# A vision tower's layer: the combined weight of the global attention formed during the local attention

## The edit

The same steps are done in turns 3 to 8 of the local attention. VectorE centres the weights at the end of turn 3; TensorE forms the product in turn 4 and the transpose in turn 5, both in columns of bank 7 from 384 on, ahead of that turn's output projection; VectorE copies them out once that projection is ready; it takes the largest value at the end of turn 6, GpSimd reduces it over the partitions in its turn 7, and VectorE forms the three parts at the end of turn 8. At the end of the local attention only the clearing of the two buffers is left.

```diff
 # GpSimd, in the loop over turns
-            g.wait_ge(S["product_max_ready"], 1)
-            g.partition_all_reduce(sc[:, 1:2], sc[:, 0:1], 128, bass.bass_isa.ReduceOp.max).then_inc(S["product_max_ready"], 1)
+                if u == 7:
+                    g.wait_ge(S["product_max_ready"], 1)
+                    g.partition_all_reduce(sc[:, 1:2], sc[:, 0:1], 128, bass.bass_isa.ReduceOp.max).then_inc(S["product_max_ready"], 1)
 # TensorE, ahead of the output projection of unit d
                     t.wait_ge(S["win_out_t_copied"], d + 1)
+                    if d == 1:
+                        t.wait_ge(S["glob_weights_centred"], 3)
+                        t.matmul(bank[7][:, 384:512], wq2[:, :], wk2[:, :], start=True, stop=True).then_inc(S["glob_products_ready"], 1)
+                    elif d == 2:
+                        t.transpose(bank[7][:, 384:448], wv2[:, :], cs[0:64, C_ID:C_ID + 64]).then_inc(S["glob_products_ready"], 1)
 # TensorE, behind the loop
-            t.wait_ge(S["glob_weights_centred"], 3)
-            t.wait_ge(S["tokens_t_copied"], UNITS)
-            t.matmul(bank[2][:, 0:128], wq2[:, :], wk2[:, :], start=True, stop=True).then_inc(S["glob_products_ready"], 1)
-            t.transpose(bank[3][:, 0:64], wv2[:, :], cs[0:64, C_ID:C_ID + 64]).then_inc(S["glob_products_ready"], 1)
 # VectorE: the steps as functions (their instructions stood behind the loop before)
+            def centre_weights():
+                v.wait_ge(S["glob_weights_loaded"], NW2)
+                for wgt in (wq2, wk2, wv2):
+                    for hf in (1, 0):
+                        l = v.tensor_scalar(wgt[:, 64 * hf:64 * hf + 64], wgt[:, 64 * hf:64 * hf + 64], wgt[:, 63:64], None, ALU.subtract)
+                        if hf:
+                            ch(l)
+                    l.then_inc(S["glob_weights_centred"], 1)
+            def take_product(u):
+                if u == 1:
+                    v.wait_ge(S["glob_products_ready"], 1)
+                    ch(v.tensor_copy(an[:, :], bank[7][:, 384:512]))
+                elif u == 2:
+                    v.wait_ge(S["glob_products_ready"], 2)
+                    ch(v.tensor_copy(wvx[:, 0:64], bank[7][:, 384:448]))
+            def product_max():
+                ch(v.tensor_tensor(wvx[:, 64:66], cs[:, C_ID + 63:C_ID + 65], cs[:, C_ID + 127:C_ID + 129], ALU.add))
+                v.tensor_reduce(sc[:, 0:1], an[:, :], AX.X, ALU.max, apply_absolute_value=True).then_inc(S["product_max_ready"], 1)
+            def product_parts():
+                v.wait_ge(S["product_max_ready"], 2)
+                ch(v.tensor_scalar(sc[:, 1:2], sc[:, 1:2], 1e-30, None, ALU.max))
+                ch(v.reciprocal(sc[:, 2:3], sc[:, 1:2]))
+                ch(v.tensor_scalar(an[:, :], an[:, :], sc[:, 2:3], None, ALU.mult))
+                for j in range(3):
+                    v.tensor_copy(a3[:, j, :], an[:, :]).then_inc(S["product_part_ready"], 1)
+                    if j < 2:
+                        v.wait_ge(S["product_part_ready"], j + 1)
+                        ch(v.tensor_tensor(an[:, :], an[:, :], a3[:, j, :], ALU.subtract))
 # VectorE, in the loop over turns
                     v.wait_ge(S["projection_ready"], d + 1)
+                    take_product(d)
...
                     split(xvu, xnu, 63).then_inc(S["tokens_normed"], 1)
+                if u == 3:
+                    centre_weights()
+                elif u == 6:
+                    product_max()
+                elif u == 8:
+                    product_parts()
```

## The computation

```python
h = _L0_tok_ref(x, w1, b1, w2, b2, pos_emb)              # local attention in windows
h = h + _L0_attn_ref(_layernorm(h), Wq, Wk, Wv)          # global attention
h = h + _L0_ffn_ref(_layernorm(h), Wr, br, W1, b1, W2, b2, gamma, beta)

def _L0_attn_ref(x, Wq, Wk, Wv):
    q, k, v = x @ Wq.T, x @ Wk.T, x @ Wv.T
    att = softmax(q @ k.T) * 64 ** -0.5
    return att @ v
```

## The kernel as it stood

| what | value |
|---|---|
| time, median of 3 runs | 1287.81 us (1287.29 to 1291.36) |
| the profiled execution's own time | 1288.12 us |
| its span in the profile | 1286.2 us |
| TensorE matmul busy | 1112.1 us, 86% |
| VectorE busy | 913.9 us, 71% |
| ScalarE busy | 697.0 us, 54% |
| GpSimd busy | 294.1 us, 23% |
| mean granted clock of TensorE | 0.946 |

### Its profile

How to read it: one execution, slowest core, us unless ns; L and a number is a source line. 1 busy time by engine, 2 the same in 40 slices (tenths; PEclk the granted TensorE clock), 3 DMA queues, 4 the chain that set the end, 5 groups by cost and what they waited for, 6 DMA issues and landing times.

```text
span 1286.2 us, 24485 instructions
## 1 busy us (share of the span) xinstructions
PE 1112.1 (86%) x9525; PEld 685.0 (53%) x9525; DVE 913.9 (71%) x1872; ACT 697.0 (54%) x1543; POOL 294.1 (23%) x298
## 2 busy tenths in 40 slices
PE   4666656663899999999999999999999999999992
PEld 3555545552255555545555554555555555467882
DVE  5799999997866666676666666666666665145786
ACT  3555555551166666555665665666665666625541
POOL 4655665552000000000000000000000000013776
PEclk9988899886699999999999999999999999999996
DMA  9440000000100000000000000000000000000222
GB/s 133 50 52 2 2 2 3 2 2 1 33 1 1 1 1 1 1 1 2 1 1 1 1 1 1 1 2 1 1 1 1 1 1 1 1 1 15 58 57 76
DMA packets 50540, 16.50 MB, mean 13 GB/s; under 512 B 46008, under 2 KB 50168, under 8 KB 50424
## 3 DMA queue, kind: packets, MB, share of 16 engines
q1 hardware_dynamic: 50210, 14.45, 6.9%
q10 hardware_dynamic: 214, 0.48, 0.1%
HBM read 11.64 MB, written 6.49 MB: 14 GB/s over the span
## 4 chain that ended last, share of the span: by engine, by line
PE 67%; DVE 24%; issue 6%; ACT 2%; POOL 1%; DVEq 0%; ACTq 0%; POOLq 0%
PE bank L861 22%; PE bank L850 20%; PE bank L815 10%; DVE scr L1045 3%; DVE scr L1140 3%; PE bank L908 2%; PE bank L920 2%; DVE scr L995 2%; PE bank L837 2%; PE bank L949 2%; DVE xv L987 2%; PE bank L806 2%; PE bank L761 1%; DVE scr L1022 1%; DVE ln_q L977 1%
## 5 line engine op out<-in xcount | busy, mean ns | idle before, releaser
L655 ACT ACTIVATE scr<-bank,sc 128x320 f32<-128x320 f32 x1000 | 444.1, 536 | 249.3 <-PE bank L850 248.4
L1140 DVE TENSOR_REDUCE scr<-bank 128x1 f32<-128x448 f32 x700 | 401.9, 619 | 230.6 <-PE bank L815 223.9
L850 PE MATMUL bank<-scr,xt 128*128 128x320 f16 x2000 | 362.4, 302 | 4.2 <-ACT scr L655 4.2
L861 PE MATMUL bank<-scr,xv 128*64 128x320 f32 x2000 | 291.8, 438 | 0.0
L850 PEld LDWEIGHTS bank<-scr,xt 128*128 128x128 f16 x2000 | 179.7, 99 | 164.0 <-issue 49.5
L815 PE MATMUL bank<-xt,scr 128*128 128x448 f16 x700 | 228.1, 367 | 5.3 <-DVE scr L1140 1.8
L475 POOL TENSOR_TENSOR ln_s<-ln_s,nhalf 128x5 f32<-128x5 f32 x50 | 58.8, 1177 | 716.7 <-DVE ln_s L981 692.9
L861 PEld LDWEIGHTS bank<-scr,xv 128*64 128x64 f32 x2000 | 135.1, 137 | 131.0 <-ACT scr L655 24.2
L815 PEld LDWEIGHTS bank<-xt,scr 128*128 128x128 f16 x700 | 69.1, 99 | 62.6 <-DVE scr L1140 31.5
L455 POOL TENSOR_TENSOR scr<-scr,cs 32x768 f32<-32x768 f32 x40 | 76.0, 1899 | 3.1
L713 PE MATMUL bank<-scr 128*32 128x128 f32 x800 | 35.0, 335 | 43.1 <-issue 40.8
(11 more groups left out here) (176 smaller groups left out, 1277.0 us busy)
## 6 DMA issues: line engine op xcount, KB each, us to landing
scr<-in_x SPq DMA_DIRECT2D x6, 756.0 KB, 8.3
tokens<-scr SPq DMA_DIRECT2D x20, 160.0 KB, 2.1
out<-tokens SPq DMA_DIRECT2D x55, 56.0 KB
scr<-in_x SPq DMA_DIRECT2D x2, 476.0 KB, 7.8
scr<-in_W SPq DMA_DIRECT2D x3, 256.0 KB, 4.4
scr<-in_x SPq DMA_DIRECT2D x2, 280.0 KB, 6.9
cs<-in_cst ACTq DMA_DIRECT2D x1, 411.0 KB, 5.0
wt<-in_wts SPq DMA_DIRECT2D x1, 361.0 KB, 4.7
```

The costliest lines, as they stand in the source:

```text
L655: a.activation(p32[g % NP][:, HF * hf:HF * hf + HF], bank[(2 * g + hf) % 4][:, 0:HF], ACT.Exp, scale=sc[:, 1:2]).then_inc(S["exp_ready"], 1)
L850: l = t.matmul(bank[n % 4][:, 0:HF], xt[:, kt * 128:kt * 128 + 128], q[i % 3][:, HF * hf:HF * hf + HF], start=j == 0, stop=j == 1)
L861: l = t.matmul(bank[4][64 * hf:64 * hf + 64, 0:HF], xv[:, kt, :], p32[s % NP][:, HF * hf:HF * hf + HF], start=k == 0, stop=k == TILES - 1)
L1140: v.tensor_reduce(mxk[i % 2][:, n // NKC, n % NKC:n % NKC + 1], job_bank(idx)[:, 0:KC], AX.X, ALU.max).then_inc(S["job_used"], 1)
```

## Measured

Run time went up by 0.69%.

| what | before | after |
|---|---|---|
| time, median | 1289.03 us (1287.29 to 1291.36) | 1298.34 us (1296.15 to 1299.3) |
| ratio to before, 95% interval | | 1.0069 [1.0046, 1.0091] |
| the profiled execution's own time | 1288.12 us | 1299.3 us |
| its span | 1286.2 us | 1297.5 us |

The kernel became about 9 us slower, 0.7%, and the interval of the ratio lies wholly above 1. The forecast of 1288 us with its range up to 1291.2 us missed.

A forecast was written before the change was run, and what follows sets the result against it. The prediction took VectorE as the limit in the local attention and a serial chain behind it; minus 5.2, plus 4.6, plus about 0.8 made some 0.2 us slower, so 1288 us, range 1284.8 to 1291.2 us.

The forecast's parts named there:

- 5.2 us are gained behind the last unit: Between local and global attention, only the transposed tokens are still waited for, so all behind the clearing starts 5.2 us earlier.
- VectorE pays some 4.6 us inside the local attention, where it is the limit: Work moved from behind the last unit, some 4.6 us on VectorE, lengthens the local attention's units, VectorE being busy 12.83 of 13 us.
- About 0.8 us more by company with GpSimd's copies: In the local attention, three insertions each wait for one or two GpSimd copies of about 0.37 us: 0.5 to 1.5 us more.
- What TensorE and GpSimd get on top disappears in their idle time: In the local attention, TensorE (busy 8.14 of 13 us) and GpSimd (8.79) take their added steps at no cost.
- The strongest way to the other side: GpSimd's reduction or steps among its copies hold up a local-attention unit several us: about 1293 us; slower by over 0.3%: chance 0.12.

## Afterwards

### Why the prediction was wrong

The main cause of the slower time is GpSimd's reduction over partitions, put between GpSimd's usual operations: for its 0.38 us of work GpSimd stands still 5.84 us before it and 6.96 us behind it, beside a change of its configuration each time, and since the next thing that it owes is the shift of the scores, ScalarE and then VectorE stand still with it. The turn of the local attention takes 23.51 us where it took 14.38 us. With the reduction alone added to the kernel before, in the same turn, the time rose by 0.64% [0.41, 0.88]; with the change made but the reduction replaced by a copy of one column it was that of the kernel before, ratio 0.9998 [0.9978, 1.0018].

- *5.2 us are gained behind the last unit.* Right: the stretch from the last subtraction to the clearing of the buffers fell from 6.80 to 1.71 us, so 5.09 us.
- *VectorE pays some 4.6 us inside the local attention, where it is the limit.* Right in kind, a little too much: centring 1.4, the largest value 0.5 and the parts 2.16 us lengthen the turns, together some 4.0 us; the two copies out of bank 7 aren't seen in the turns' lengths.
- *About 0.8 us more by company with GpSimd's copies.* Not found: the three parts took 2.15 us (146.97 to 149.12 us) where GpSimd's copies ran until 147.87 us, and 2.12 us alone (318.59 to 320.71 us in the kernel before); the centring took 1.48 us against 1.41.
- *What TensorE and GpSimd get on top disappears in their idle time.* This is the step that failed. It held for TensorE: VectorE takes both moved products without a wait in the changed kernel. For GpSimd it put the reduction at nothing, where it occupies GpSimd 13.2 us (5.84 + 0.38 + 6.96), in a turn of 14.4 us in which GpSimd is busy for about two thirds (8.79 of 13 us in a plain stretch). VectorE had work of its own for the first part of that; 9.13 us came through.
- *The strongest way to the other side.* Named as a risk was that the reduction, or the steps among GpSimd's copies, holds up a unit because GpSimd returns late to the score shift. That is what happened, by the reduction; but it was priced at 5 us, without a row for the price, where the turn grew by 9.13 us, and slower by over 0.3% got a chance of only 0.12.

The sum with the measured terms: minus 5.1, plus 4.0, plus 9.1, some 8 us slower; measured were 9.3 us between the medians, with an interval of 6 to 12 us.

The trace of the kernel before could have warned. There GpSimd's idle 6.05 us ahead of the reduction were put down to VectorE's largest value; but GpSimd changed its configuration at 312.1 us and the reduction started at 318.18 us, 0.56 us behind VectorE's result (317.62 us). So two waits may have lain side by side, of which the profile named one. With only the reduction and the parts put back to the end, the largest value ready long before, the reduction still started 5.42 us behind GpSimd's last operation. The length of the way back couldn't be seen there at all: its change of configuration stands at 318.5 us, but GpSimd's next operation comes only at 405.20 us. So at the end of GpSimd's work the reduction was cheap: VectorE waited 0.97 us for it in the kernel before, with other work beside the pause, and 3.98 us where that work had been moved away.

The Trainium skill, GPSIMD Engine Reference, section Instruction dispatch, says that code for GpSimd can be loaded while a program runs, and that the first call of freshly loaded code pays approximately 6 us, with no instruction in the profile that shows it. The traces agree for the way to the reduction: 5.4 to 5.8 us in the four kernels in which its input had long been ready. For the way back to the usual operations they have 6.9 to 7.0 us in three.

That the pauses are a load of code is only argued: shown is that each begins at a change of configuration, that two neighbouring reductions pay once (the second started 0.37 us behind the first), and that a plain copy in the same place has no such pause. No load is seen in the traffic: the instruction queues carry 76 and 40 packets in all kernels, with or without the reduction, and the DMA engines' busy share in the 14 us around the pauses is 0.00.

### What to carry to other kernels

Before a step is moved to another place on an engine, ask what it costs there in the state of that engine, not only how long its own row is: here a reduction over partitions of 0.38 us held GpSimd for 13.2 us between its usual operations and cost the kernel 9.1 us, and at the end of GpSimd's work VectorE waited 1 to 4 us for it. An idle time that the profile puts down to another engine can hide a second wait of the same length; look for a configuration row at its start. If a value over all partitions is wanted in the middle of a pipeline, look for a place where GpSimd owes nothing soon after, and put several such reductions side by side.

### What the runs showed of the hardware

GpSimd stood still 5.4 to 5.8 us between its usual operations and a reduction over partitions whose input was ready, and 6.9 to 7.0 us on the way back; both stand in the timeline only as idle time. The change of configuration ahead of the reduction doesn't wait for the data: in the kernel before it stands at 312.1 us, right behind GpSimd's last operation, while the largest value came at 317.62 us. VectorE's three-part split took 2.15 us with GpSimd's copies beside its first 0.9 us, and 2.12 us alone.
